# Mask products by array quadrants, two heads at a time, in a cross-attention kernel

**Profiler page.** How to read it: one execution, slowest core, us unless ns; L and a number is a source line. 1 busy time by engine, 2 the same in 40 slices (tenths; PEclk the granted TensorE clock), 3 DMA queues, 4 the chain that set the end, 5 groups by cost and what they waited for, 6 DMA issues and landing times.

```text
span 290.8 us, 5599 instructions
## 1 busy us (share of the span) xinstructions
PE 250.7 (86%) x1903; PEld 142.2 (49%) x1920; DVE 188.3 (65%) x659; ACT 143.7 (49%) x273; POOL 92.1 (32%) x108
## 2 busy tenths in 40 slices
PE   0799999698488999899999999998999789869991
PEld 0345756466254456454545455454545345436550
DVE  3181875958969967678778868768684256614440
ACT  1167474435025576555747467655567433315440
POOL 2551683522601500003120021102035622676533
PEclk9999999979689999999999999999999999968997
DMA  6990365332373769720000999821005852668400
GB/s 167 405 428 41 89 150 142 95 99 72 89 172 103 153 213 324 185 81 2 2 0 28 299 400 376 235 50 45 24 0 188 309 225 85 212 200 267 162 20 7
DMA packets 20811, 44.67 MB, mean 154 GB/s; under 512 B 1670, under 2 KB 15757, under 8 KB 19824
## 3 DMA queue, kind: packets, MB, share of 16 engines
q1 hardware_dynamic: 9296, 30.63, 33.2%
q10 hardware_dynamic: 9824, 10.00, 11.7%
q0 software_dynamic: 1664, 3.69, 3.6%
HBM read 30.90 MB, written 13.93 MB: 154 GB/s over the span
## 4 chain that ended last, share of the span: by engine, by line
PE 57%; DVE 16%; ACT 11%; issue 7%; DMA 5%; POOL 1%; POOLq 0%; SPq 0%; DVEq 0%
PE banks L1306 7%; PE banks L1291 7%; PE banks L1226 6%; DVE scores_unused L977 6%; PE banks L1376 5%; PE banks L1091 5%; PE banks L1287 4%; ACT p_region L716 4%; ACT q_region L700 3%; PE banks L1142 3%; PE banks L1222 3%; PE banks L1403 2%; DMA ctx_region<-ctxT_dram 2%; DVE token_rows L791 2%; DMA q_region<-binned_dram,mask_bias 2%
## 5 line engine op out<-in xcount | busy, mean ns | idle before, releaser
L977 DVE CUSTOM_DVE_ANT_0 scores_unused<-banks,mask_bias 128x512 bf16<-128x512 f32 x128 | 84.1, 689 | 19.9 <-PE banks L1226 19.1
L716 ACT ACTIVATE p_region<-banks 128x1024 f32<-128x1024 f32 x64 | 65.0, 1019 | 35.9 <-PE banks L1291 35.0
L1291 PE MATMUL banks<-q_region,k_region 80*128 80x256 bf16 x256 | 48.9, 272 | 2.0 <-ACT q_region L700 1.0
L1226 PE MATMUL banks<-k_region,q_region 80*128 80x512 bf16 x128 | 48.1, 388 | 1.6 <-DVE max L977 1.5
L487 POOL TENSOR_TENSOR ln_rstd<-ln_var_eps,minus_half 128x2 f32<-128x2 f32 x16 | 12.2, 764 | 115.4 <-DVE ln_var_eps L785 115.4
L1287 PE MATMUL banks<-mask_bias_by_key,ident_bf 128*128 128x512 bf16 x111 | 42.2, 380 | 0.0
L1291 PEld LDWEIGHTS banks<-q_region,k_region 80*128 80x128 bf16 x256 | 25.1, 98 | 27.7
L1306 PE MATMUL banks<-p_region,values 128*9 128x256 f32 x512 | 30.6, 380 | 0.0
L1376 PE MATMUL banks<-k_region,q_region 128*64 x64 | 23.0, 483 | 1.5 <-ACT q_region L747 0.8
L1377 PE MATMUL banks<-k_region,q_region 128*64 128x352 f32 x64 | 23.0, 484 | 0.0
L569 POOL DMA_INDIRECT binned_dram<-token_rows,mask_bias x8 | 8.2, 1022 | 44.9 <-issue 44.9
(11 more groups left out here) (146 smaller groups left out, 442.2 us busy)
## 6 DMA issues: line engine op xcount, KB each, us to landing
binned_dram<-ctx_region ACTq DMA_DIRECT2D x2, 4626.0 KB, 23.7
k_region<-experts_dram SPq DMA_DIRECT2D x17, 544.0 KB, 5.3
k_region<-k_parts_dram SPq DMA_DIRECT2D x4, 1152.0 KB
k_region<-experts_dram SPq DMA_DIRECT2D x1, 3808.0 KB, 19.0
q_region<-q_parts_dram SPq DMA_DIRECT2D x12, 192.0 KB
k_region<-mask1k_dram SPq DMA_DIRECT2D x1, 2048.0 KB, 11.5
k_region<-mask_dram SPq DMA_DIRECT2D x1, 2048.0 KB, 15.8
k_parts_dram<-q_region SPq DMA_DIRECT2D x4, 384.0 KB, 2.8
```

The source lines that it names most:

```text
L716: a.activation(pt[:, u % 2, j, :, :].rearrange("p (c t) q -> p c (t q)", c=2), ps[:, c:c + 2, :], ACT.Exp, scale=float(D1) ** -0.5).then_i ...
L977: return v.tensor_tensor_reduce(out=junk[:, q, :], in0=scores, in1=m1b[:, QT * (u // 4) + q, :], scale=1.0, scalar=-3e38, op0=ALU.add, op1 ...
L1226: return m.matmul(out, qst[0:R, (u * GH + j) * SQ + q * P:(u * GH + j) * SQ + (q + 1) * P], kst[0:R, (u * GH + j) * SK:(u * GH + j + 1) * ...
L1291: last = m.matmul(out[:, t * SQ:(t + 1) * SQ], kst[0:R, k:k + P], qst[0:R, (u * GH + j) * SQ:(u * GH + j + 1) * SQ], start=False, stop=Tru ...
```

**Old kernel.**

| | before |
|---|---|
| median of 3 runs | 289.55 us (289.22 to 290.48) |
| the profiled execution's own time | 292.62 us |
| its span in the profile | 290.8 us |
| PE busy | 250.7 us (86%), 1903 instructions |
| DVE busy | 188.3 us (65%) |
| ACT busy | 143.7 us (49%) |
| mask by identity, L1287, 128x512 | 111 records, mean 380 ns |
| by-key scores, L1291, 80x256 | 256 records, mean 272 ns |
| by-query scores, L1226, 80x512 | 128 records, mean 388 ns |
| weighing, L1306, 128x256 f32 | 512 records, mean 380 ns |
| exp, L716, 128x1024 | 64 records, mean 1019 ns |
| granted TensorE clock, 120 to 200 us | 1.00 |

**Reference program.**

```python
x = x + _L0_xattn_ref(_layernorm(x), ctx_1024, mask_BxSxS2_bf1, ...)   # 2 heads of 64
x = x + _L0_ffn_ref(_layernorm(x), ...)
x = x + _L1_xattn_ref(_layernorm(x), ctx_1024, ctx_1024, mask_Bx1xSxS2_ik1, ...)
x = x + _L1_ffn_ref(_layernorm(x), ...)                                # 8 experts, one per token

def _L1_xattn_ref(q, k, v, mask, ...):                                  # 16 heads of 8
    ...
    scores = jnp.einsum('bhsd,bhtd->bhst', qh, kh) / math.sqrt(D_K)
    scores = jnp.where(mask == 0, jnp.float32(-1000000000.0), scores)
    attn = jax.nn.softmax(scores, axis=-1)
    out = jnp.einsum('bhst,bhtd->bhsd', attn, vh)
    out = out.transpose(0, 2, 1, 3).reshape(q.shape[0], -1, D_MODEL)
    return out @ wO_w.T + wO_b
```

**Modification.** The mask's bias is put into all four score banks at once for two heads. Each 128 x 128 identity product of 512 columns becomes two 64 x 64 ones, by rows 0 to 63 and 64 to 127 of the array; for the second bank of a head they write crosswise (rows 0 to 63 into output partitions 64 to 127, and the other way round), and the host swaps the halves of those mask tiles to suit. The four banks' masks wait for the exponentials of both heads of the pair before. The maxima are turned at the start of the second pair, behind the weighing, and ScalarE copies them before it takes that pair's first exponential. O moves from bank M to bank A, five other jobs from A to M, and `normalise` runs one head sooner.

```diff
--- before.py
+++ after.py
@@ -78,7 +78,7 @@
 PLACE = {name: "A" for name in ("lnT", "q", "PV", "l2T", "rr", "vv", "l3T", "wO", "nT", "lg")}
 PLACE |= {name: "M" for name in ("k0_", "wo", "kk", "fm", "oT", "pos", "Q")}
 PLACE |= {name: "T" for name in ("v0_", "K", "V")}
-MOVED = {}
+MOVED = {("l2T", 3): "M", ("wO", 0): "M", ("lg", 0): "M", ("lg", 1): "M", ("lg", 2): "M"}
 AHEAD = 2
 EARLY_AT = {"Q": 13, "parts": 13, "n0": -7, "q": -5, "k0_": -5, "PV": 5, "kk": 9, "wo": 6, "s2": 6, "n2": 7, "fm": 8, "n3": 12, "l2T": 8}
 LATE_AT = {"k2": 9, "V": 4, "l3T": 12, "s0": -8, "rr": 9, "lnT": -6, "v0_": 2, "vv": 11, "s3": 11, "K": 3}
@@ -152,14 +152,14 @@
     jobs.append(("X0", "M"))
     for u in range(UNITS):
         for j in range(GH):
+            if j == 3 and u >= 1:
+                jobs.append((f"O{u - 1}", "A"))
             if j == 1 and u >= 1:
                 jobs.append((f"W{u - 1}", "A"))
-            if j == 2 and u + 1 < UNITS:
+            jobs += [(f"{n}{b}", MOVED.get((n, b), PLACE[n])) for n, b in BESIDE1.get((u, j), []) if n in PLACE]
+            if j == 1 and u + 1 < UNITS:
                 jobs.append((f"X{u + 1}", "M"))
-            if j == 3 and u >= 1:
-                jobs.append((f"O{u - 1}", "M"))
-            jobs += [(f"{n}{b}", MOVED.get((n, b), PLACE[n])) for n, b in BESIDE1.get((u, j), []) if n in PLACE]
-    jobs += [(f"W{UNITS - 1}", "A"), (f"O{UNITS - 1}", "M")]
+    jobs += [(f"W{UNITS - 1}", "A"), (f"O{UNITS - 1}", "A")]
     for at in experts_parts():
         jobs += [(f"{n}{b}", "M") for n, b in BESIDE2.get(at, []) if n in PLACE]
     return jobs
@@ -726,9 +726,9 @@
                         act.wait_ge(blank_set, 2)
                         act.dma_start(bins_d[ph].rearrange("(s p) c -> p s c", p=P),
                                       blank.unsqueeze(1).broadcast_to([P, BINS_ROWS[ph] // P, ROW])).then_inc(bins_blank[ph], 16)
-                    exps(u, j)
                     if j == 2 and u + 1 < UNITS:
                         minus_max_rows(u + 1)
+                    exps(u, j)
                     for kind, b in BESIDE1.get((u, j), []):
                         beside(kind, b)
 
@@ -1050,7 +1050,7 @@
                     if h % GH == GH - 1 and h < GH * UNITS:
                         dve.wait_ge(sq_used, 2 * (h - LEAD + 1))
                         minus_maximum(h // GH)
-                    if j == 1 and u >= 2:
+                    if j == 0 and u >= 2:
                         normalise(u - 2)
                     for kind, b in BESIDE1.get((u, j), []):
                         beside(kind, b)
@@ -1272,26 +1272,34 @@
                     copied(pe, ("K", "V")[q] + str(B - 1))
                 score_q(u, j, q, ps[:, 4 + q, :]).then_inc(sq_ready, 1)
 
-            def scores_k(u, j, c):
-
-                b, n = u // 4, 4 * u + j
-                if j == 0 and c == 0:
-                    copied(pe, f"X{u}")
-                if u % 4 == 0 and j == 0 and c == 0:
+            def masks(u, pair):
+
+                b, n = u // 4, 4 * u + 2 * pair
+                if u % 4 == 0 and pair == 0:
                     pe.wait_ge(m1k_conv, b + 1)
                 if n < 2:
-                    copied(pe, f"QS{2 * LEAD - 4 + 2 * n + c}")
-                elif c == 0:
-                    pe.wait_ge(exp1, n - 1)
-                out = ps[:, 2 * (j % 2) + c, :]
-                m.matmul(out, identB, m1kb[:, b * KT + 2 * c:b * KT + 2 * c + 2, :].rearrange("p t q -> p (t q)"),
-                         start=True, stop=False, skip_group_check=True)
-                for t in range(2):
-                    k = (u * GH + j) * SK + (2 * c + t) * P
-                    last = m.matmul(out[:, t * SQ:(t + 1) * SQ], kst[0:R, k:k + P],
-                                    qst[0:R, (u * GH + j) * SQ:(u * GH + j + 1) * SQ], start=False, stop=True, skip_group_check=True)
-                if c == 1:
-                    last.then_inc(st_ready, 1)
+                    for k in range(4):
+                        copied(pe, f"QS{2 * LEAD - 4 + k}")
+                else:
+                    pe.wait_ge(exp1, n)
+                for k in range(4):
+                    c = k % 2
+                    for half in range(2):
+                        r = slice(64 * half, 64 * (half + 1))
+                        o = slice(64 * (half ^ c), 64 * ((half ^ c) + 1))
+                        m.matmul(ps[o, k, :], identB[r, r], m1kb[r, b * KT + 2 * c:b * KT + 2 * c + 2, :].rearrange("p t q -> p (t q)"),
+                                 start=True, stop=False, skip_group_check=True)
+
+            def scores_k(u, j):
+
+                if j == 0:
+                    copied(pe, f"X{u}")
+                for c in range(2):
+                    for t in range(2):
+                        k = (u * GH + j) * SK + (2 * c + t) * P
+                        last = m.matmul(ps[:, 2 * (j % 2) + c, t * SQ:(t + 1) * SQ], kst[0:R, k:k + P],
+                                        qst[0:R, (u * GH + j) * SQ:(u * GH + j + 1) * SQ], start=False, stop=True, skip_group_check=True)
+                last.then_inc(st_ready, 1)
 
             def weigh(u, half_of_keys):
 
@@ -1325,23 +1333,26 @@
 
             turn_max(0)
             for u in range(UNITS):
-                for j in range(GH):
-                    h = GH * u + j + LEAD
-                    scores_q(h, 0)
-                    scores_k(u, j, 0)
-                    if j == 1 and u >= 1:
-                        scores_k(u, j, 1)
-                        scores_q(h, 1)
+                h = GH * u + LEAD
+                for pair in range(2):
+                    j = 2 * pair
+                    if pair == 1 and u + 1 < UNITS:
+                        turn_max(u + 1)
+                    scores_q(h + j, 0)
+                    masks(u, pair)
+                    scores_q(h + j, 1)
+                    scores_k(u, j)
+                    scores_k(u, j + 1)
+                    scores_q(h + j + 1, 0)
+                    for kind, b in BESIDE1.get((u, j), []):
+                        beside(kind, b)
+                    if pair == 1 and u >= 1:
+                        turn_out(u - 1)
+                    scores_q(h + j + 1, 1)
+                    if pair == 0 and u >= 1:
                         weigh(u - 1, 0)
                         weigh(u - 1, 1)
-                    else:
-                        scores_q(h, 1)
-                        scores_k(u, j, 1)
-                    if j == 2 and u + 1 < UNITS:
-                        turn_max(u + 1)
-                    if j == 3 and u >= 1:
-                        turn_out(u - 1)
-                    for kind, b in BESIDE1.get((u, j), []):
+                    for kind, b in BESIDE1.get((u, j + 1), []):
                         beside(kind, b)
             pe.wait_ge(moe_w_in, 32)
             expert = []
@@ -1475,7 +1486,8 @@
         experts[0:size, :, 2 * I + n * D:2 * I + (n + 1) * D] = a["L1_ffn_down_w"][:, :, at:at + size].transpose(2, 0, 1)
 
     m1 = a["mask_Bx1xSxS2_ik1"].reshape(B, SQ, SK)
-    by_key = m1.transpose(0, 2, 1)
+    by_key = m1.transpose(0, 2, 1).reshape(B, KT, 2, P // 2, SQ).copy()
+    by_key[:, KT // 2:] = by_key[:, KT // 2:, ::-1]
     arrays = {
         "x_dram": a["x"].reshape(TOK, D),
         "ctxT_dram": a["ctx_1024"].reshape(B * SK, D).T,
```

**Estimate beforehand.** TensorE was taken to bound the second attention, 8.33 us a unit; 0.57 us of masks plus 0.55 us of hole less 0.83 us of barrier, with side jobs 0.35 us, times 16 gave 5.5 us: 284.0 us, range 279.0 to 289.5.

**Effect.** New time over old: 1.0465, so slower.

The changed kernel takes 303.97 us (median of 10 runs, 301.8 to 305.93) against 290.65 us of the kernel before on the same chips (median of 10, 288.64 to 292.68). The ratio is 1.0465, with a 95% interval of 1.0422 to 1.0509: 13.3 us slower, where 5.5 us faster was forecast.

A forecast was written before the change was run, and what follows sets the result against it.

The forecast's parts named there:

- times 16: 5.5 us: Second attention: a net gain of 0.35 us per unit, side jobs included, taken for all sixteen units, giving 5.5 us.
- quadrants overlapping only two by two: Slow case: masks stay at 0.87 us a pair, unit grows some 0.25 us, 293.5 us in all; chance of slower 0.11.
- four abreast: Masks of the second attention: four quadrant products run at a time, so masks take 0.87 us a unit instead of 1.75.
- the change of shape: Masks of each pair: 0.15 us given back for changing the shape of the array, leaving a saving of 0.57 us.
- net gain of 0.35 us a unit: Each second-attention unit: 0.57 + 0.55 - 0.83 is 0.3 us, with side jobs 0.35 us.
- hole: Each unit: turned outputs start 0.55 us late until ScalarE empties the shared bank; the move to another bank removes this.
- barrier on both exponentials: All four banks' masks wait for both previous exponentials; first pair hides it, second returns 0.8 us of waiting per unit.
- side jobs fill the waits: Second attention: side jobs fill some of the barrier's waiting, raising the net gain from 0.3 to 0.35 us a unit.

**Why the prediction was wrong.**

A unit is four heads of one batch, sixteen in all, and each but the first holds one weighing, the product of the unit before with the values. Times of units are read from the start of one weighing to the start of another.

**The main cause: the first unit, and the half clock behind it.** The loss is 13.3 us (303.97 against 290.65 us; 11.7 us between the two profiled executions). In the profiles 9.6 us stand at the second weighing already (116.37 against 106.73 us). With the first of the sixteen units alone put in pairs in the kernel before, full mask products and all, the time rose from 291.15 to 301.21 us, and the fourteen units behind the second weighing took 123.50 us as before. With nothing changed in the new kernel but useless products in its two gaps of 1.54 and 2.85 us, the clock stayed at 1.00 and the time fell to 296.51 us (290.05 us before, on the same chip). There the second weighing started at 110.22 us. So of the 9.6 us some 6.15 us are the price of the half clock (work at 1.2 GHz in place of 2.4 GHz, and the longer waits that this causes). The other 3.5 us are left with the clock at 1.00: they are the waits of the new order, of which 0.5 us come between the first weighing and the second (9.12 against 8.58 us).

**How the gaps came about.** In the first unit no weighing stands between the second head's scores and the turned maxima, so "directly behind the weighing" is there directly behind scores whose maxima VectorE has not begun. And masks for all four banks wait for four first maxima, not two. Before, TensorE had a third head's scores to do ahead of the turned maxima. The half clock then closes a circle: the side job that VectorE waits for took 1.91 us instead of 1.03 us, so that the maxima came later still.

The Trainium skill says, in "TensorE: Matmul & The Clock Gate", Part 1, that the gate passes half of the clock's pulses or all of them, by how busy the engine has been recently. The trace agrees as to the two levels: matmuls of 512 columns that start 0.22 us apart at a granted 1.00 started 0.42 us apart at 0.50 (in the changed kernel, a by-query score product at 90.00 us and the side job behind it at 90.42 us).

**The step of the prediction that failed first** was to take one clean unit as sixteen alike ("times 16: 5.5 us"). It set the cost of the start, and of the clock there, at nothing; the start cost 9.6 us. The first unit, without a weighing and with a side job on VectorE's path, was never walked through. Its strongest way to the slow side, quadrants overlapping only two by two with 293.5 us, named the wrong mechanism and was 10 us short.

**Quadrants: right in kind, a little too large.** The forecast was four abreast, a saving of 0.57 us a unit. From the trace of the changed kernel (start us, length us):

```profile
194.88 0.39 PE L1226 MATMUL banks<-k_region,q_region 80*128 80x512 bf16 x1
195.20 0.63 PE L1290 MATMUL banks<-mask_bias_by_key,ident_bf 64*64 64x512 bf16 x8
195.76 0.39 PE L1226 MATMUL banks<-k_region,q_region 80*128 80x512 bf16 x1
```

Eight quadrant products take 0.56 us, where four full ones take 0.87 us. But they start 0.32 us behind the product ahead of them, where a full one starts after 0.22 us. With full products back, the first unit in the old order in both kernels, the fourteen units took 132.61 us instead of 126.58 us, so the saving was 6.0 us or 0.43 us a unit. The term that was too small is the change of shape: forecast at 0.15 us a pair, it is 0.22 us, 0.10 us ahead of the eight and 0.12 us in them. The Trainium skill says in "TensorEngine Tiling (Array Packing)", Key Properties, that a change of the tiling mode drains the engine; the trace agrees as far as it goes, as four abreast would take 0.44 us (two slots of 0.22 us) and the stretch took 0.56 us.

**The rest of the unit: wrong sign.** Forecast was a net gain of 0.35 us a unit; the fourteen units got 3.0 us longer, 126.50 against 123.49 us, with the clock at 1.00 in both. With quadrants worth 6.0 us, the pair order and the new banks cost 9.1 us, 0.65 us a unit, where the forecast had 0.28 us (0.83 us of barrier less 0.55 us of hole). With full products in the pair order TensorE idled 15.6 us in the fourteen units (132.61 us less 117.06 us busy), against 7.7 us before (123.49 less 115.78), so that 7.8 us of the 9.1 us are waits.

Both terms of the forecast missed. The hole, turned outputs that wait for ScalarE to empty their bank, was taken as 0.55 us in every unit; in the kernel before it is there in six of the fourteen, 2.5 us in all (TensorE's waits from the second weighing to the last: us in total, times, longest us):

```profile
PE banks L1091 <- ACT q_region L700: 2.5, 6, 0.6
```

The barrier on both exponentials was taken as 0.83 us in every unit, 11.6 us in fourteen; in the changed kernel TensorE waited for an exponential at the masks three times, 0.7 us in all. In two further kernels the masks of the first two banks no longer waited for the second exponential, and the turned outputs were back in their old bank. The fourteen units took 1.3 us less in the one (125.21 against 126.50 us), and 0.9 us less in the other, as other waits grew (125.67 against 126.58 us, the first unit in the old order in both).

The forecast let side jobs fill the waits. The trace says that they make new ones. In the changed kernel the turned maxima stand directly behind the side job that has just used their bank, and the turned outputs behind the one that has used theirs. TensorE's waits by engine and line, from the second weighing to the last of the changed kernel (us in total, times, longest us):

```profile
PE banks L1226 <- DVE max L977: 2.0, 5, 0.5
PE banks L1091 <- ACT mask_bias L663: 1.8, 3, 0.7
PE banks L1325 <- DVE neg_max_parts L1001: 1.3, 2, 0.7
PE banks L1091 <- DVE token_rows L873: 1.2, 2, 0.6
PE banks L1325 <- DVE q_split_rest L859: 1.2, 2, 0.6
PE banks L1325 <- DVE mask_bias L925: 1.0, 1, 1.0
PE banks L1325 <- ACT normed_T L660: 0.9, 2, 0.5
PE banks L1325 <- DVE mask_bias L929: 0.9, 1, 0.9
```

L1325 turns the maxima. The lines for it add up to 5.3 us here, 6.3 us with two smaller ones; the same list of the kernel before has no entry for the turned maxima at all. Of the 6.3 us 1.3 us are maxima that VectorE had not finished, and 5.0 us a bank that a side job had just used. L1091 turns the outputs here; with three smaller lines it waits 4.6 us for its bank. A unit in which both have to wait for their banks, and one in which only the turned outputs do:

```profile
182.56 1.92 PE L1314 MATMUL banks<-p_region,values 128*9 128x256 f32 x32
...
185.32 0.28 PE L1325 MATMUL banks<-ident_bf,neg_max_parts 128*8 128x128 bf16 x2 [0.47 <-ACT normed_T L660]
...
188.91 0.44 PE L1091 MATMUL banks<-constants,ctx_region 128*128 128x128 f32 x2 [0.58 <-DVE token_rows L873]
...
192.15 1.91 PE L1314 MATMUL banks<-p_region,values 128*9 128x256 f32 x32
...
200.80 1.92 PE L1314 MATMUL banks<-p_region,values 128*9 128x256 f32 x32
...
205.96 0.44 PE L1091 MATMUL banks<-constants,ctx_region 128*128 128x128 f32 x2 [0.51 <-ACT mask_bias L663]
```

From 182.56 to 192.15 us it is 9.59 us, where the same unit took 8.59 us before (171.69 to 180.28 us). The unit from 200.80 to the weighing at 209.31 us takes 8.51 us, against 8.83 us before: the change gains 0.3 us there, with one of the two waits gone. That the handing over of banks (5.0 and 4.6 us, against 2.5 us before) is the larger part of the 9.1 us is read from these waits; no run took the side jobs away from there, so it is argued and not shown.

**What to carry to other kernels.**

A steady unit tells what a change is worth in the steady part only: walk the first unit by itself, because there the work that is to cover a new wait may not exist yet. A short wait can cost more than its length: gaps of 1.54 and 2.85 us brought 6.15 us of half clock with them. Look at the granted clock of the profile wherever the change opens a gap. And a job moved directly behind another in the same bank inherits the time that another engine takes to empty it.

**What the runs showed of the hardware that was not expected.**

- In the first unit of the changed kernel the clock fell to half some 1.5 us behind a gap of 1.54 us, with other products on either side of it. Some 0.8 us behind the next gap, of 2.85 us, it fell again and stayed at half for some 13.6 us (96.4 to 110 us) although TensorE was busy most of that time. Filling the gaps with 18 products without use made the kernel 7.5 us faster (303.97 to 296.51 us; by the ratios to the kernel before, 1.0465 to 1.0206), and kept the clock at 1.00.
- Mask products in quadrants and full ones behave differently at this edge. With the first unit in the old order, and gaps of 0.32 and 1.24 or 1.25 us in both, the granted clock between 93 and 112 us was 0.69 with quadrants and 1.00 with full products. Why is open: quadrants leave TensorE busy for less time, and the longer gap ends at 90.66 us in the one and at 91.98 us in the other. A third kernel, with quadrants and the turned outputs back in their old bank, speaks against the place of the gap: it ends at 91.63 us there, and the clock was 0.64.
- Two row halves and two column halves of the array ran at once, with the two row halves writing different partitions of the same bank: eight products of 512 columns took 0.56 us, less than the 0.87 us that two at a time would take at 0.22 us each.
